# Sums of a graph attention: their room kept from the start and cleared by GpSimd, and the first records loaded at the head of the stage

## The diff under test

The room of the sums is taken from the beginning of the kernel and not after the sort. GpSimd clears it in the count, behind its own small clearings there, and waits for the end of the clearing as its last act in that stage. VectorE's clearing at the head of the attention is gone, and the waits for all clearings count 8 and not 9. In the attention the queue of SyncE sends for the records of the first two groups as its first act and not after the preparations. Nothing else is changed.

```diff
@@ count_edges, gpsimd
             pool.wait_ge(padded, 3)
             nc.gpsimd.memset(blank[:, :, LOC:LOC + 1], float(2 * P - 1)).then_inc(padded, 1)
             nc.gpsimd.memset(blank[:, :, DST:DST + 1].bitcast(I32), NB * P - 1).then_inc(padded, 1)
+            nc.gpsimd.memset(sums[:, :, :], 0.0).then_inc(sums_cleared, 1)
+            pool.wait_ge(sums_cleared, 1)
@@ attend, sync
+            def load_records(turn):
+
+                need(sp, pair_keyed, 4 * (turn.g - 2))
+                sp.dma_start(rec[:, turn.slot], rec_dram[bass.ds(turn.g * (G * P), G * P), :].rearrange("(p t) w -> p t w", t=G)).then_inc(rec_in[turn.slot], 16)
+
+            load_records(Turn(0, 0))
+            load_records(Turn(0, 1))
             sp.dma_start(tile_block, blocks_dram.rearrange("(a t) -> a t", a=1).to_broadcast([P, TPP * P])).then_inc(blocks_in, 16)
             sp.dma_start(weights[0:RPE, 0:DH], Wq_rpe).then_inc(rpe_in, 16)
...
-            load_records(Turn(0, 0))
-            load_records(Turn(0, 1))
             walk(sp, 0, GROUPS - 1, GROUPS, step)
@@ attend, scalar (start_rows) and tensor, and vector before the packing
-                    act.wait_ge(cleared, 9)
+                    act.wait_ge(cleared, 8)
...
@@ attend, vector
-            nc.vector.memset(sums[:, :, :], 0.0).then_inc(cleared, 1)
             nc.vector.memset(maxima_row[:, :], -FAR).then_inc(cleared, 1)
@@ graph_network
         c = {name: k.sb(name, [P, P]) for name in ("ident", "row")}
+        sums = k.sb("sums", [P, NB, DIM + H])
         with ExitStack() as sorting:
...
-        sums = k.sb("sums", [P, NB, DIM + H])
```

More of the change, by code:

```diff
@@ L129, in over, with count_edges @@
     return ap.unsqueeze(1).to_broadcast([p, n, a])
-def count_edges(nc, k, c, src, dst, Wqkv, bqkv, w, bias_rows, ones_bf, e, rec_dram, counts):
+def count_edges(nc, k, c, src, dst, Wqkv, bqkv, w, bias_rows, ones_bf, e, rec_dram, counts, sums):
     bias = k.sb("bias", [1, DH * 2 + DIM])
@@ L148, in count_edges @@
     padded = k.sem("padded")
+    sums_cleared = k.sem("sums_cleared")
     weights_in = k.sem("weights_in")
@@ L761, in _ @@
             sp.wait_ge(packing, 7)
-            def load_records(turn):
-                need(sp, pair_keyed, 4 * (turn.g - 2))
-                sp.dma_start(rec[:, turn.slot], rec_dram[bass.ds(turn.g * (G * P), G * P), :].rearrange("(p t) w -> p t w", t=G)).then_inc(rec_in[turn.slot], 16)
             def load_queries(turn):
@@ L897, in _ @@
             nc.vector.tensor_tensor(split[:, 2], left[:, :], split[:, 1], ALU.subtract).then_inc(rpe_step, 2)
-            dve.wait_ge(cleared, 9)
+            dve.wait_ge(cleared, 8)
             dve.wait_ge(blocks_in, 16)
@@ L1056, in _ @@
         def _(pe):
-            pe.wait_ge(cleared, 9)
+            pe.wait_ge(cleared, 8)
             pe.wait_ge(rpe_placed, 96)
@@ L1732, in graph_network @@
             with ExitStack() as stage:
-                count_edges(nc, Room(nc, stage, "count"), c, src, dst, Wqkv, bqkv, w, bias_rows, ones_bf, e, rec_dram, counts)
+                count_edges(nc, Room(nc, stage, "count"), c, src, dst, Wqkv, bqkv, w, bias_rows, ones_bf, e, rec_dram, counts, sums)
             with ExitStack() as stage:
```

## The program it belongs to

```python
qkv = x @ Wqkv + bqkv                      # q, k: 16 heads of 8; v: 16 heads of 16
s, t = edge_index                          # source and target of each edge
qe = q[s] * SCALE + (edge_attr @ Wq_rpe + bq_rpe)
ke = k[t] + (edge_attr @ Wk_rpe + bk_rpe)
compat = einsum('ehd,ehd->eh', qe, ke)
attn = segment_softmax(compat, s, n)       # over the edges of one source node
out = segment_sum(v[t] * attn, s, n)       # (12500, 256)
x = layernorm(x + out)                     # then the diffusion and a second layernorm
```

## Where the time went without the edit

| what | before |
|---|---|
| time, median of 3 runs | 7651.11 us (7650.64 to 7652.59) |
| the profiled execution's own time | 7648.35 us |
| its span in the trace | 7646.6 us |
| mean granted TensorE clock | 0.864 |
| busy TensorE / VectorE / ScalarE / GpSimd | 84% / 73% / 56% / 64% |
| first DMA issue of the attention's stage | at 2305.32 us |
| first and last comparison of the count | at 27.88 and 225.03 us |

### Its profile

How to read it: one execution, slowest core, us unless ns; L and a number is a source line. 1 busy time by engine, 2 the same in 40 slices (tenths; PEclk the granted TensorE clock), 3 DMA queues, 4 the chain that set the end, 5 groups by cost and what they waited for, 6 DMA issues and landing times. The chain is left out here.

```text
span 7646.6 us, 188957 instructions
## 1 busy us (share of the span) xinstructions
PE 6389.2 (84%) x42178; PEld 4727.1 (62%) x42179; DVE 5558.0 (73%) x21205; ACT 4250.4 (56%) x12514; POOL 4914.2 (64%) x4908
## 2 busy tenths in 40 slices
PE   5777777777766999999999999997888888888885
PEld 4556556555555777777777777776444444444443
DVE  9877777777767888888888888887555555555555
ACT  0233333333334566666666566654777777777776
POOL 0477777777774566666666566650777777777771
PEclk6787787778778999999999999995888888888887
DMA  4111111111114555555555556573000000000012
GB/s 149 29 38 39 39 38 38 38 38 39 39 34 138 162 163 166 164 167 168 164 167 166 160 165 168 164 154 71 15 14 14 14 14 14 14 14 14 14 14 70
DMA packets 649325, 628.14 MB, mean 82 GB/s; under 512 B 185752, under 2 KB 564735, under 8 KB 649088
## 3 DMA queue, kind: packets, MB, share of 16 engines
q0 software_dynamic: 209792, 355.68, 19.0%
q1 hardware_dynamic: 411072, 244.55, 11.2%
q10 hardware_dynamic: 28224, 25.70, 1.0%
HBM read 535.48 MB, written 89.91 MB: 82 GB/s over the span
## 5 line engine op out<-in xcount | busy, mean ns | idle before, releaser
L801 POOL DMA_INDIRECT attend_kv<-kv_dram,attend_rec x1664 | 1718.0, 1032 | 1144.8 <-PE attend_sum_ps L1084 638.4
L1445 POOL DMA_INDIRECT diffuse_far<-stalks_dram,diffuse_rec x1664 | 1651.8, 993 | 692.0 <-issue 505.6
L592 POOL DMA_INDIRECT records_dram<-sort_rec,sort_row x1564 | 1540.9, 985 | 525.3 <-issue 467.4
L1558 PE MATMUL diffuse_flow_ps<-diffuse_placed,diffuse_dst_hot 128*128 128x392 f32 x3328 | 1648.8, 612 | 208.5 <-DVE diffuse_placed L1521 207.8
L1084 PE MATMUL attend_sum_ps<-attend_kv,attend_hot 128*128 128x272 f32 x3328 | 1120.2, 423 | 109.7 <-DVE attend_kv L934 94.4
L577 ACT ACTIVATE sort_table<-sort_table_ps 128x98 f32<-128x98 f32 x1568 | 399.4, 255 | 1311.9 <-PE sort_table_ps L536 1228.7
L1521 DVE SCALAR_TENSOR_TENSOR diffuse_placed<-all_row,diffuse_of,diffuse_differs 128x392 f32<-128x392 f32 x1664 | 998.2, 620 | 0.1
L500 PE MATMUL sort_other_ps<-all_ident,sort_src_f 128*128 128x128 f32 x1568 | 580.5, 370 | 454.9 <-DVE sort_junk_r L459 444.4
L955 DVE TENSOR_TENSOR all_sums<-all_sums,attend_sum_ps 128x272 f32 x1664 | 718.6, 432 | 245.6 <-PE attend_sum_ps L1084 237.6
L539 PE MATMUL sort_first_ps<-sort_table,sort_hot_pT 128*128 128x98 f32 x3136 | 869.5, 368 | 0.1
L1558 PEld LDWEIGHTS diffuse_flow_ps<-diffuse_placed,diffuse_dst_hot 128*128 128x128 f32 x3328 | 571.8, 216 | 232.9 <-DVE diffuse_placed L1521 210.1
(11 more groups left out here) (225 smaller groups left out, 14223.8 us busy)
## 6 DMA issues: line engine op xcount, KB each, us to landing
attend_q<-queries_dram SPq DMA_DIRECT2D x1664, 64.0 KB
attend_kv<-kv_dram,attend_rec POOLq DMA_INDIRECT x1664
diffuse_far<-stalks_dram,diffuse_rec POOLq DMA_INDIRECT x1664
records_dram<-count_blank SPq DMA_DIRECT2D x32, 806.0 KB, 17.6
attend_rec<-records_dram SPq DMA_DIRECT2D x208, 124.0 KB, 3.2
diffuse_rec<-records_dram SPq DMA_DIRECT2D x208, 124.0 KB
records_dram<-sort_rec,sort_row POOLq DMA_INDIRECT x1564
kv_dram<-sort_kv ACTq DMA_DIRECT2D x98, 192.0 KB
```

Source lines behind the costliest of these rows:

```text
L592: nc.gpsimd.indirect_dma_start(rec_dram[:, :], bass.IndirectOffsetOnAxis(ap=row[0:parts, h, j:j + 1], axis=0), rec[0:parts, h, j], None).t ...
L801: nc.gpsimd.indirect_dma_start(kv[:, turn.slot, t, 0:DH + DIM], None, kv_dram[:, :], bass.IndirectOffsetOnAxis(ap=rec[:, turn.slot, t, DST ...
L1445: nc.gpsimd.indirect_dma_start(far[:, turn.slot, t], None, stalks_dram[:, :], bass.IndirectOffsetOnAxis(ap=rec[:, turn.slot, t, DST:DST + ...
L1558: nc.tensor.matmul(flow_ps[:, :, :], dst_hot[:, turn.slot, t], placed[:, t], start=False, stop=False).then_inc(tile_into, 1)
```

## Measured

The kernel needs nearly the same time, 0.16% less.

The changed kernel took 7641.10 us against 7651.04 us before (medians of 14 runs each). The ratio of the means is 0.9984, 95% interval 0.9976 to 0.9992, so it is faster by 0.16%, about 12 us by the ratio. The profiled execution took 7635.97 us, with a span of 7634.2 us and a mean granted TensorE clock of 0.865.

A forecast was written before the change was run, and what follows sets the result against it. The prediction took VectorE's clearing to bound the attention's head and VectorE's comparisons the count: -23.7 us at the head plus 8.5 us in the count gives -15.2 us, 7636 us, between 7625 and 7641.

The forecast's parts named there:

- some 24 us at the head of the attention: Attention's head: clearing off the path and records sent first give 25.7 us, less 2 us for queueing weights: net about -23.7 us.
- some 8.5 us coming back in the count: Count: VectorE's cast waits for GpSimd's clearing until about 28 us, so the edges' first cast starts near 30, not 21.55.
- the queue of the weights: Attention's head: small weights queue behind the records and the tile numbers' broadcast; 2 us taken off the gain as an estimate.
- bad case: GpSimd's clearing and VectorE's count alternate, costing twice 22 us, and the weights' queue keeps most of the gain: near 7672 us.
- the 22.27 us of the row: Attention's head: VectorE's clearing of the sums delays the weights' splits and placing; moving it takes 22.27 us off the path.
- The 3.4 us for the records sent first: Attention's head: records lie ready when the weights' parts are placed, so TensorE's first transposes come up to 3.4 us earlier.
- one pair of rows: Count, before the change: a VectorE copy of 1.49 us ended 0.14 us after GpSimd's 1.44 us clearing, so VectorE seemed to stand.

## Review

### Why the prediction was right, and where its terms were off

The forecast was a gain of 15 us, 7636 us with a range of 7625 to 7641: faster by some 24 us at the head of the attention, with some 8.5 us coming back in the count. The measured median, 7641.10 us, lies 0.1 us above the end of that range; the ratio of 0.9984, taken of the 7651.11 us that the forecast counted from, gives 7639 us, inside it, and its interval (0.9976 to 0.9992) holds the forecast. A gain of 0.16% is "within 0.2%", to which the forecast gave 0.42, and not "faster by over 0.2%", which it held likelier at 0.55. The same kernel timed again gave 0.9990 (0.9979 to 1.0002), which by itself is not clear of no gain.

Direction and mechanism held, and so did both large sums: 24.9 us at the head where 23.7 had been forecast, 7.45 us in the count where 8.5 had been. The gain came out 3 to 5 us smaller. The sum of the head was right only by luck, since errors in its parts cancelled: the forecast added 22.3 - 2 + 3.4 us for the clearing, the queue of the weights and the records, and the first pair of traces shows 27.8 - 4.8 + 3.4 - 1.3 us, some 25 us (the last term is the slower placing of the weights' parts, which the forecast did not have). The forecast's bad case, 7672 us, does not follow from its own conditions (twice 22 us more, with most of the 23.7 us lost, is over 7680 us), and nothing like it came.

**The main cause of the gain is VectorE's clearing of the sums, taken off the head of the attention.** The head, from the stage's first DMA issue to TensorE's first transposes, fell from 38.69 to 13.76 us. With only the clearing moved it was 14.60 us; with only the records sent for first, 35.40 us. So 24.1 us belong to the clearing. The records bring 3.3 us alone and, up to the first transposes, nothing that shows beside the moved clearing: three profiles with both halves have 13.76, 14.78 and 15.46 us (the last with ScalarE's clearing in the count, the attention's code the same).

**The clearing was dearer than its row.** The forecast took the 22.27 us of the row. But in each kernel with this clearing the row starts 5.60 us after the first issue, and in each without it VectorE's first row starts at 0.07 or 0.08 us. Taking the clearing away gave back both: VectorE's next row began 27.85 us after the first issue and now begins 0.08 us after it, 27.8 us less. For 26656 elements that is 0.96 elements a ns, where the row alone would be 1.20. The Trainium skill, page "VectorE: DVE Perf Modes", section "Zero memsets can be issued as uint32 (trn2)", says that a memset takes one cycle per element, and the page "SBUF — State Buffer", section "SBUF: two separate sides", in the list "Reading the diagram", has VectorE at 0.96 GHz; an estimate from the two is 27.8 us, which agrees with the 27.8 us measured and not with the row. That the row begins late fits best. But the trace doesn't show what the engine did in the 5.60 us, and as every such clearing here has the same size, a fixed delay ahead of it isn't excluded.

**The new wait for the weights was taken as 2 us and is 4.83 us.** Without the clearing VectorE is ready for the weights 0.8 us after the stage's first issue, and they are sent for behind the broadcast of the tile numbers (832 KB) and, in the changed kernel, the first records. With the broadcast alone ahead of them the wait is 3.63 us; with the records too it is 4.70, 4.83 and 5.74 us in three profiles, so the records add 1.1 to 2.1 us.

**The 3.4 us for the records sent first are real alone, and don't show at the head in company.** Alone they shortened the head by 38.69 - 35.40 = 3.3 us. Beside the moved clearing the head is 14.60 us without them and 13.76 to 15.46 us with them. They make the weights 1.1 to 2.1 us later, and from the issue of the DMAs that place the weights' parts to TensorE's start it takes 6.55 to 7.66 us, where those DMAs took 5.21 us when the records came after them. In that stretch GpSimd's gathers of the early records already run. With the records first and the long head kept, those gathers had been issued some 7 us before the parts, and the same stretch took 5.33 us. So the gathers probably slow the parts; that was not tried by itself. Behind the head the early records do gain something: from the stage's first DMA issue to the loop's first sum it takes 46.99 us without them and 43.54 to 44.56 us with them, 2.4 to 3.4 us.

**GpSimd's clearing stopped VectorE, as forecast from one pair of rows.** The forecast read it from a copy of 256 elements that lasted 1.49 us beside a clearing of 1.44 us. In the changed kernel the bias cast of 0.41 us lasted 12.67 us and ended 0.27 us after GpSimd's clearing; the count ended 7.45 us later, where 8.5 had been forecast (the clearing ended at 26.94 us, not near 28). With ScalarE clearing the same room at the same time the cast took 0.41 us and the count ended at 227.99, 0.3 us from before. The Trainium skill, "SBUF — State Buffer", section "Who interferes with whom", gives the rule: VectorE and GpSimd share a pair of ports by an exclusive lock, copies and casts of VectorE can be among the instructions that need it, who starts first holds it for the whole instruction, and ScalarE has ports of its own. These traces agree: 12.67 us for a cast that came 9.96 us after GpSimd's clearing had begun, 0.41 us for the same cast beside ScalarE's clearing.

**The forecast gave the loop no term, and part of the gain seems to have gone there.** Count and head together give 17.5 us in the first pair of traces, and the whole shows about 12, and 8 when the same kernel was timed again. The attention's loop took 2822 and 2835 us in two profiles of the changed kernel against 2816 before. TensorE is busy for 93% of it, and the 13 us between the two profiles of one kernel go with the granted clock: 135 us of the loop at 1.2 GHz in the first, 169 us in the second, and half of that difference is 17 us. So much of the scatter is the clock's wander. The 6 us between the kernel before and the first profile are not: there the time at 1.2 GHz is the same, 134 and 135 us, and where the 6 us come from stays open. The place of the sums is not the reason: with it alone changed the loop was 2813.9 us and the ratio 0.9998.

There is a hint that the short head itself lengthens the loop. The four profiles with the short head have 162 us at 1.2 GHz in the mean and those with the long head 141; on the two chips where the experiments took profiles of both, the loops behind the short head are 13 and 21 us longer; and all four timings with the short head fell 5 to 11 us short of what the traces' starts give. When VectorE cleared a second time at the head, so that the head was long again, the loop was 2818.7 us with 135 us at 1.2 GHz. So the shorter head seems to be paid for in part by more time at the lower clock in the loop. That is supported by these means and not settled: single profiles scatter as widely as the difference, the mean granted clocks of the timed executions don't tell the kernels apart (0.8656 to 0.8669 with the short head and for the kernel before beside them alike), and no run shows why the clock should do so.

### What to carry to other kernels

A long clearing that moves to an idle engine isn't free where VectorE and GpSimd meet: look for VectorE rows far over their usual length that end just as a GpSimd row ends, and give the clearing to ScalarE, or to a stretch without such VectorE work, where there is one. Here ScalarE gave the count its 7 us back, though the whole time (0.9981 against 0.9984 of the kernel before) doesn't show it. When the largest term of a head goes, price the next waits behind it: here the weights in the DMA queue took back 4.8 us, and the second half of the change no longer showed at the head. A gain of 0.2% ahead of a loop that TensorE's clock paces needs a dozen runs of each kernel or more (with 11 to 14 of the new kernel the intervals here reach 0.08% to 0.12% to either side) and the row-by-row sum beside them, since two profiles of one kernel differed by 13 us in that loop alone and by 1 us in the head.

### What the runs showed of the hardware that was not expected

The same 128 x 26656 clearing shows rows of 22.27 us on VectorE, 22.36 us on GpSimd and 22.42 us on ScalarE, but on VectorE it held up the head for 27.8 us, with a lag of 5.60 us ahead of the row in four kernels of four. The loop's length is near 2750 us (2742 to 2755 in eight profiles) plus half of the time that TensorE's clock spent at 1.2 GHz in it, 134 to 176 us.
